# Four graph layers on one core: the perceptron's ring of gathered rows has eight groups in place of four

### What is the reference?

```python
source, target = (edge_index[0], edge_index[1])
ef = jnp.concatenate([x[source], x[target]], axis=1)
h = jax.nn.leaky_relu(layer_norm(ef @ w1 + b1, g1, be1), SLOPE)
h = jax.nn.leaky_relu(layer_norm(h @ w2 + b2, g2, be2), SLOPE)
h = h * edge_attr[:, None]
out = jax.ops.segment_sum(h, target, num_segments=N)
```

### What was edited?

`xs` and `xd` get eight groups, each with a semaphore of its own. GpSimd waits for `turned` of seven groups back instead of three. TensorE takes its place in the ring from its own loop index, so its body holds eight groups: 16 groups are unrolled ahead of its loop (12 before), the loop makes 10 passes of eight groups (21 of four before), and the rest is unrolled. The programs of ScalarE, VectorE and SyncE stay as they are.

```diff
-               + [f"{s}{u}" for s in ("src", "dst", "written") for u in range(DEEP)])
+               + [f"{s}{u}" for s in ("src", "dst") for u in range(TWICE)] + [f"written{u}" for u in range(DEEP)])
...
-        xs, xd = sb("xs", [P, DEEP, Q, C]), sb("xd", [P, DEEP, Q, C])
+        xs, xd = sb("xs", [P, TWICE, Q, C]), sb("xd", [P, TWICE, Q, C])
...
                 def body(i, u):
-                    g, b, times = i * TWICE + u, u % DEEP, i * 2 + u // DEEP
+                    g, b, times = i * TWICE + u, u, i * 2 + u // DEEP
                     half, at = u // DEEP, u % DEEP * Q
                     if at == 0:
                         pool.wait_ge(sm["rows"], times * 2 + 2)
-                    if after(i, u, DEEP, TWICE):
-                        pool.wait_ge(sm["turned"], g - (DEEP - 1))
-                    if at == 0 or after(i, u, DEEP, TWICE):
+                    if after(i, u, TWICE, TWICE):
+                        pool.wait_ge(sm["turned"], g - (TWICE - 1))
+                    if at == 0 or after(i, u, TWICE, TWICE):
                         pool.sem_inc(sm["pass_pool"], 1)
...
-                            pool.wait_ge(sm[f"src{place % DEEP}"], (was * 2 + place // DEEP) * (16 * Q) + 16 * Q)
-                            pool.wait_ge(sm[f"dst{place % DEEP}"], (was * 2 + place // DEEP) * (16 * Q) + 16 * Q)
+                            pool.wait_ge(sm[f"src{place}"], was * (16 * Q) + 16 * Q)
+                            pool.wait_ge(sm[f"dst{place}"], was * (16 * Q) + 16 * Q)
...
                 def turn(i, u):
-                    g = i * DEEP + u
+                    g = i * TWICE + u
                     pe.wait_ge(sm[f"src{u}"], i * (16 * Q) + 16 * Q)
                     pe.wait_ge(sm[f"dst{u}"], i * (16 * Q) + 16 * Q)
-                    if after(i, u, 1):
+                    if after(i, u, 1, TWICE):
...
                 def body(i, u):
                     for lag, step in ((0, turn), (1, first_product), (3, turn_hidden), (4, second_product), (2, count)):
-                        if live(*before_by(i, u, lag)):
-                            step(*before_by(i, u, lag))
+                        if live(*before_by(i, u, lag, TWICE), TWICE):
+                            step(*before_by(i, u, lag, TWICE))
...
-                rounds(pe, body, 4, 3)
+                rounds(pe, body, 4, 2, deep=TWICE)
```

More of the change, by code:

```diff
@@ L1460, in first_product @@
                 def first_product(i, u):
-                    g = i * DEEP + u
+                    g = i * TWICE + u
                     pe.wait_ge(sm["copied_src"], g + 1)
                     pe.wait_ge(sm["copied_dst"], g + 1)
-                    if after(i, u, 2):
+                    if after(i, u, 2, TWICE):
                         pe.wait_ge(sm["normed1"], g - 1)
@@ L1493, in count @@
                 def count(i, u):
-                    pe.wait_ge(sm["hot"], i * DEEP + u + 1)
+                    pe.wait_ge(sm["hot"], i * TWICE + u + 1)
                     for q in range(Q):
```

### What did one profiled run look like?

The page is one execution under the profiler, slowest core; times in us unless marked ns, Lnnn a source line. Parts: engine busy times, 40 slices in busy tenths (PEclk is TensorE's granted clock), DMA queues, the critical chain, the costliest instruction groups (busy, mean ns, idle before and its releaser), DMA issues. The chain is left out here.

```text
span 8157.7 us, 130602 instructions
## 1 busy us (share of the span) xinstructions
PE 4785.0 (59%) x26165; PEld 3776.7 (46%) x26166; DVE 4214.3 (52%) x13750; ACT 2497.1 (31%) x6182; POOL 4267.0 (52%) x4642
## 2 busy tenths in 40 slices
PE   3666666678688654368766574444444434416557
PEld 2545554567577554357645353332232323315445
DVE  3666666356255337525476485444444444465438
ACT  0555555346421241142043184111111111103129
POOL 3666661025645565566567644555555555517740
PEclk7777777999799775578887697666666666657669
DMA  1222223679588668657554284111111111113348
GB/s 28 63 65 65 65 63 120 224 257 340 179 284 289 209 198 291 209 173 248 169 168 140 69 289 134 50 50 47 48 48 50 46 49 48 45 48 112 84 128 294
DMA packets 616835, 1119.22 MB, mean 137 GB/s; under 512 B 124786, under 2 KB 133392, under 8 KB 616336
## 3 DMA queue, kind: packets, MB, share of 16 engines
q1 hardware_dynamic: 299984, 547.66, 20.1%
q10 hardware_dynamic: 183456, 334.05, 12.0%
q0 software_dynamic: 133280, 236.29, 11.0%
HBM read 675.98 MB, written 441.55 MB: 137 GB/s over the span
## 5 line engine op out<-in xcount | busy, mean ns | idle before, releaser
L505 PE MATMUL agg_bank<-agg_msgs,agg_onehot 128*128 x7840 | 1426.0, 341 | 822.6 <-DVE agg_onehot L450 466.1
L505 PEld LDWEIGHTS agg_bank<-agg_msgs,agg_onehot 128*128 128x128 f32 x7840 | 1259.4, 244 | 1020.2 <-issue 1016.9
L450 DVE TENSOR_TENSOR agg_onehot<-iota,rel 128x512 f32<-128x512 f32 x1176 | 811.2, 690 | 1027.3 <-PE agg_bank L505 332.6
L368 POOL DMA_INDIRECT agg_msgs<-near,agg_rows x784 | 784.8, 1001 | 541.9 <-PE agg_bank L505 260.9
L368 POOL DMA_INDIRECT agg_msgs<-y,agg_rows x784 | 804.0, 1026 | 423.5 <-issue 206.7
L1754 POOL DMA_INDIRECT by_source<-score_line,score_places x392 | 396.9, 1013 | 777.6 <-issue 777.3
L1803 PE MATMUL score_look<-score_rounded,score_loT 128*128 128x392 bf16 x392 | 178.8, 456 | 749.6 <-ACT score_loT L1872 315.4
L1436 POOL DMA_INDIRECT mlp_xs<-in_x,mlp_rows x392 | 405.9, 1036 | 265.4 <-issue 126.4
L549 ACT ACTIVATE agg_kept<-agg_bank 128x512 f32<-128x512 f32 x294 | 175.9, 598 | 1171.6 <-PE agg_bank L505 769.0
L365 POOL DMA_INDIRECT agg_weight<-weights,agg_rows x392 | 416.2, 1062 | 170.4 <-issue 107.0
L547 ACT ACTIVATE agg_kept<-agg_bank,inv_root 128x128 f32<-128x128 f32 x784 | 228.2, 369 | 885.5 <-PE agg_bank L505 563.5
(11 more groups left out here) (348 smaller groups left out, 11901.6 us busy)
## 6 DMA issues: line engine op xcount, KB each, us to landing
sums<-agg_kept ACTq DMA_DIRECT2D x490, 256.0 KB
agg_first<-start ACTq DMA_DIRECT2D x196, 256.0 KB
agg_first<-y ACTq DMA_DIRECT2D x196, 256.0 KB
messages<-mlp_m SPq DMA_DIRECT2D x98, 256.0 KB
agg_first<-in_x ACTq DMA_DIRECT2D x98, 256.0 KB
agg_msgs<-messages SPq DMA_DIRECT2D x98, 256.0 KB
l_z<-sums SPq DMA_DIRECT2D x98, 256.0 KB
x<-l_o POOLq DMA_DIRECT2D x98, 256.0 KB
```

Of the source, the lines that this page charges most:

```text
L368: pool.indirect_dma_start(msgs[:, j, :], None, table[:, :], bass.IndirectOffsetOnAxis(ap=rows[:, third, j:j + 1], axis=0)).then_inc(sm[f"g ...
L450: nc.vector.tensor_tensor(onehot[:, j, :, :], k.iota[:, 0:P].unsqueeze(1).to_broadcast([P, Q, P]), k.rel[:, ds(i * (4 * Q) + j * Q, Q)].un ...
L505: t.matmul(bank[:, column[q], :], onehot[:, j, q, :], messages[:, slot[q], :], start=False, stop=True, skip_group_check=True)\
```

### What were the times without the change?

| what | before |
| --- | --- |
| time, median of 3 runs (range) | 8184.54 us (8136.63 to 8190.76) |
| the profiled execution: its time, its span | 8159.33 us, 8157.7 us |
| mean granted TensorE clock | 0.744 of full speed |
| busy over the span: TensorE, VectorE, ScalarE, GpSimd | 59%, 52%, 31%, 52% |
| gathers of the perceptron: first start to last start | 97.7 to 1279.6 us |
| first and last transposition of gathered rows | 109.4 to 1304.0 us |
| perceptron, 250 to 1250 us: busy PE, DVE, ACT, POOL | 657.94, 636.09, 518.01, 678.01 us |
| the same 1000 us: granted clock, mean share of DMA | 0.75, 0.21 |

### What was predicted before the run?

With GpSimd's 138.7 us of waits gone, its own issue would bound the perceptron: floor 8,046 us from 8,184.5. A third of the waits, some 45 us, was expected to go, giving 8,140 us; range 8,050 to 8,205.

### Did it help?

About level: a run takes 0.37% more time than it did.

| | before | after |
| --- | --- | --- |
| time, median of 42 runs each | 8159.14 us | 8190.89 us |
| ratio to before, 95% interval | | 1.0037 (1.0029 to 1.0045) |
| the profiled execution's span | 8157.7 us | 8187.0 us |
| first read of the finished counts, at the stage's end | 1348.9 us | 1379.6 us |
| gathers, first start to last start | 97.7 to 1279.6 us | 97.2 to 1274.3 us |

The account below looks back on a forecast made before the run.

Parts of the forecast that it names:

- GpSimd's wait is back pressure: Perceptron's gathers: GpSimd waits on a full ring whose rows TensorE has not yet transposed, so TensorE seldom lacks rows.
- that floor: Whole kernel: 8,184.5 - 138.7 = 8,046 us, all GpSimd waits for TensorE or an unseen releaser removed.
- a third of the 138.7 us would go: Perceptron's gather ring: the likely gain, some 45 us of GpSimd's waits, for a forecast of 8,140 us.
- eight places cover a pause of TensorE well: Gather ring: pauses last some 8 us, about every 24 us; four places cover one poorly, eight well if TensorE catches up.
- the 1% that had the largest chance: Whole kernel: a time within 1% of before, chance 0.64; faster by over 1% had 0.27, slower 0.09.
- slow supply of instructions after a jump or at a block: TensorE in the perceptron: what its pauses of some 8 us, such as 724 to 730 us, look like.
- 11 jumps fewer could give back 88 us: TensorE's loop: 21 passes become 10, which could drop up to 11 pauses of 8 us, 88 us by estimate.
- The strongest way to the other side: TensorE's doubled loop: one more 8 us pause in each of 10 passes, 80 us, 8,265 us; slower by over 1%: 0.09.
- The range's lower end, 8,050 us: Whole kernel: the time it nears with all of TensorE's pauses at jumps gone; with none gone, 8,185 us.

### Why was the prediction wrong?

**The main cause.** TensorE crawls, down to one matmul every 2.8 us, while GpSimd issues its gathers by index without a break, and a pause of GpSimd is what lets it go on. GpSimd pauses only when the ring is full. Letting it run eight groups ahead moved its first pause: it began at 158 and ended at 166 us before, and it began at 208 and ended at 222 us after. In the 60 us from 160 to 220 TensorE executed 26 matmuls in place of 178 and fell 51 us behind. The fuller ring gave back 21 us of that, most of it at the end, which leaves the 30 us. With the lead (the groups that GpSimd may run ahead of TensorE) cut back to four, and the eight places and the long program kept, the kernel took 0.9998 (0.9984 to 1.0011) of the time before, against 1.0037 with a lead of eight; with a lead of two it took 0.9981 (0.9966 to 0.9997). With the lead let out from four to eight only in the middle of the stage, the crawl appeared there (23 matmuls in 50 us) and the time was 1.0039 of before. With the gathers by index replaced by plain DMAs of the same bytes, TensorE executed 408 matmuls from 110 to 184 us, with GpSimd issuing all the while, where the changed kernel executed 67.

**Right: that GpSimd's wait is back pressure.** The prediction said that GpSimd waits because TensorE is behind, and that TensorE seldom lacks rows. TensorE waited for rows 12.5 us in all before the change. The prediction also named the 138.7 us of GpSimd's waits for free places as the most that a deeper ring could remove; no run came near that floor, so it is not tested.

**The step that failed: that a third of the 138.7 us would go, since eight places cover a pause of TensorE well.** Nothing of it went: back pressure from a slower consumer did not shrink with depth here. The waits measured 144.8 us after, and 151.0 on the source rows with a lead of two. The pauses were no fixed events to be bridged either; running further ahead made the first one longer. I had said that more places only let GpSimd run ahead until eight are full, and then counted a gain all the same. What has to be counted is the cost of filling and draining: the gathers started and ended nearly when they had (97.2 to 1274.3 us against 97.7 to 1279.6), but TensorE had seven groups left to work off in place of three. From the last gather's start to the last transposition it took 59.7 us in place of 24.4. The difference of 35.3 us, less the 5.3 us by which the gathers ended sooner, is the 30 us. GpSimd did run ahead, but TensorE lost meanwhile what GpSimd gained.

**The time fell inside the range of 8,050 to 8,205, and within the 1% that had the largest chance, and that was luck.** The forecast was a gain of 45 us, and the kernel lost 30. The range reached above the old time to leave room for pauses at more places of a longer loop, and the run with the longer loop and a lead of four (0.9998) rules those out.

**Wrong: that the pauses of TensorE are slow supply of instructions after a jump or at a block, so that 11 jumps fewer could give back 88 us.** The program with half the jumps and a lead of four took the time before, so no such gain is there to see. With the 784 gathers replaced by plain DMAs of the same bytes, and TensorE's program untouched, the crawls were gone and the kernel took 347.5 us less, the perceptron 382.3. The Trainium skill, in "Runtime: NRT & Kernel Launch", section "Instruction fetch mechanics", says that instructions come over a DMA queue in blocks of 16 KiB, and that a jump to a block not held nearby stops the engine until it has been fetched. The block size agrees with the trace: before the change the instruction queue q8 carries 5 packets for 0.08 MB by 400 us. But between 500 and 1200 us, where GpSimd paused for 2 us or more 28 times before and 29 times after, most often at the end of a crawl, neither kernel's list of DMA queues holds a single instruction packet; only the two data queues appear, here after the change:

```profile
q0 software_dynamic: 14752, 30.24, 14.9%
q1 hardware_dynamic: 8208, 14.95, 6.3%
```

The pauses looked alike (nothing to wait for, a slow even pace), and I gave them the cause that I knew. The clue was in the trace of the kernel before: the slow stretch at 724 to 731 us, which the prediction looked at, ended in a pause of GpSimd that began at 730.0 us.

**The strongest way to the other side was named for the wrong thing.** It was that a loop twice as long pauses TensorE at more places, 80 us. The kernel did come out slower, but the long loop with a lead of four took 0.9998 of the time before, so that mechanism did nothing here. The range's lower end, 8,050 us, rested on the same reading: it took all pauses to be pauses at jumps.

### What carries over to other kernels?

Before making a ring deeper, see which side waits: where the producer waits for free places and the consumer never for data, depth bought nothing in these runs, and each place more is filled once at the start and drained once at the end. Here that came to 7.7 us for each group of lead (30.7 over 4). A lead of two, at 0.9981 (0.9966 to 0.9997) of the time before, points the same way, but its interval overlaps that of the lead of four. How much of the price is filling and draining, and how much the crawl that goes with gathers by index, depends on the kernel: here the filling was dear because TensorE lost 51 us meanwhile. Where an engine slows in step with what another one does, ask whether running ahead itself is the cost: back pressure can be what keeps the pace, and a wait in the producer need not be a loss.

### What did the runs show of the hardware?

While GpSimd issues DMAs by index back to back (0.95 us each, 0.30 us between), TensorE can fall to one matmul every 2.8 us with no visible wait, at a DMA traffic of 44 to 66 GB/s, and be back at full pace within a few us of GpSimd's stop. It doesn't start at once: after a stop TensorE mostly works well for 12 to 18 us beside the gathers, by its records. Starts in the crawl mostly lie 1.4, 2.1 or 2.8 us apart, all multiples of 0.7. Plain DMAs that GpSimd issues back to back (0.53 us each) did none of this, at 132 GB/s.

In the crawl other engines see TensorE's results late as well. In the profile after, the matmuls of the second group's first product begin by 130.8 us in the records, so those of the first group's lie ahead, but VectorE gets to read that result only at 157.6 us, after 51 us idle. The next hand-over in TensorE's order, the third group's eight transpositions, reaches ScalarE at 180.7 us:

```profile
157.58 0.89 DVE L1576 BATCH_NORM_STATS2 mlp_stats<-mlp_pHa 128x6 f32<-128x128 f32 x4 [51.01 <-remote]
180.68 0.60 ACT L1519 ACTIVATE mlp_xsT<-mlp_pSrc 128x512 f32<-128x512 f32 x1 [21.35 <-remote]
```

and the same two before the change:

```profile
160.11 0.89 DVE L1576 BATCH_NORM_STATS2 mlp_stats<-mlp_pHa 128x6 f32<-128x128 f32 x4 [53.49 <-remote]
165.11 0.60 ACT L1519 ACTIVATE mlp_xsT<-mlp_pSrc 128x512 f32<-128x512 f32 x1 [3.25 <-remote]
```

The same eight transpositions lie between the two hand-overs: 23.1 us after, with gathers by index going on, and 5.0 us before, where GpSimd has been quiet since 157.9 us. In both traces they are on record by 131 us. So TensorE's records can stand tens of us ahead of the results, and 23.1 us over eight is 2.9 us each, the pace of the crawl again: by this estimate TensorE crawled through these eight too, though their records lie 0.2 us apart.

By which path the gathers by index reach TensorE (its instructions, its semaphores, or the way to its operands) no run here tells, and it stays open.
